# Mixed graph layers: one layer's masked products ahead of its last node sums, the next layer's product at the body's end, and a turned product in two column halves

**Trace summary.** The page is one execution under the profiler, slowest core; times in us unless marked ns, Lnnn a source line. Parts: engine busy times, 40 slices in busy tenths (PEclk is TensorE's granted clock), DMA queues, the critical chain, the costliest instruction groups (busy, mean ns, idle before and its releaser), DMA issues. The chain is left out here.

```text
span 10098.4 us, 185167 instructions
## 1 busy us (share of the span) xinstructions
PE 8366.4 (83%) x44721; PEld 4569.6 (45%) x44721; DVE 7297.1 (72%) x16727; ACT 2126.9 (21%) x5635; POOL 6774.5 (67%) x6446
## 2 busy tenths in 40 slices
PE   5888888886999999869999997666588888888888
PEld 3333333333444444534444444554155555555556
DVE  4666666666666666555555556887699999999996
ACT  1222222220000000001111110000244444444442
POOL 2777777774777777547777775775176666676663
PEclk9888888887999999879999999998688888888887
DMA  3222222223222222223333333221111111111111
GB/s 79 67 67 67 66 68 67 67 67 38 42 41 41 41 41 40 29 49 70 68 72 69 70 70 64 73 73 50 21 32 31 31 31 31 31 31 31 31 31 22
DMA packets 680821, 506.54 MB, mean 50 GB/s; under 512 B 376556, under 2 KB 519213, under 8 KB 680622
## 3 DMA queue, kind: packets, MB, share of 16 engines
q1 hardware_dynamic: 457710, 404.30, 15.0%
q0 software_dynamic: 192512, 99.64, 7.7%
q10 hardware_dynamic: 30528, 1.74, 0.2%
HBM read 436.89 MB, written 68.10 MB: 50 GB/s over the span
## 5 line engine op out<-in xcount | busy, mean ns | idle before, releaser
L515 POOL DMA_INDIRECT rows<-h_table,idx x3328 | 3492.1, 1049 | 1467.2 <-issue 895.1
L1322 POOL DMA_INDIRECT rows<-h_table,idx x1344 | 1353.2, 1007 | 634.3 <-issue 403.2
L953 POOL DMA_INDIRECT rows<-h_table,idx x1344 | 1382.3, 1029 | 508.9 <-issue 392.0
L1338 PE MATMUL banks<-big 128*128 128x512 bf16 x6300 | 1418.0, 380 | 74.3 <-DVE chosen L1452 55.8
L1865 PE MATMUL banks<-w2m,hid 128*128 128x384 f32 x3328 | 1385.3, 568 | 93.3 <-ACT hid L1822 91.0
L975 PE MATMUL banks<-big 128*128 128x512 bf16 x6300 | 1420.3, 380 | 0.0
L1338 PEld LDWEIGHTS banks<-big 128*128 128x128 bf16 x6300 | 603.2, 98 | 878.5 <-issue 213.6
L1865 PEld LDWEIGHTS banks<-w2m,hid 128*128 128x128 f32 x3328 | 712.8, 225 | 536.4 <-issue 191.4
L975 PEld LDWEIGHTS banks<-big 128*128 128x128 bf16 x6300 | 597.8, 99 | 689.3 <-issue 4.2
L488 PE MATMUL banks<-h_nm,ab_prod 128*128 128x64 f32 x3328 | 480.4, 290 | 509.8 <-DVE msg L1952 506.7
L806 DVE TENSOR_TENSOR_SCAN run<-keep,run,banks 32x512 f32<-32x512 f32 x415 | 525.5, 1266 | 490.3 <-PE banks L721 489.8
(11 more groups left out here) (256 smaller groups left out, 11756.8 us busy)
## 6 DMA issues: line engine op xcount, KB each, us to landing
rows<-h_table,idx POOLq DMA_INDIRECT x6016, 2.4
dst_b<-in_dst_row SPq DMA_DIRECT2D x416, 128.0 KB
z<-z_dram SPq DMA_DIRECT2D x416, 128.0 KB, 2.6
dist<-in_dist SPq DMA_DIRECT2D x416, 128.0 KB
feat<-in_eaT SPq DMA_DIRECT2D x752, 64.0 KB
z_dram<-z SPq DMA_DIRECT2D x336, 128.0 KB, 2.3
keep<-keep_dram SPq DMA_DIRECT2D x416, 64.0 KB
by_edge<-in_eaT SPq DMA_DIRECT2D x416, 64.0 KB
```

The lines of the kernel that those rows point to most:

```text
L515: pool.indirect_dma_start(out=rows_of(u, j), out_offset=None, in_=table, in_offset=bass.IndirectOffsetOnAxis(ap=idx[:, u // 2, (u % 2) * T ...
L953: pool.indirect_dma_start(out=rows[:, u, j, :], out_offset=None, in_=h1_table, in_offset=bass.IndirectOffsetOnAxis(ap=idx[:, u // 2, (u % ...
L1322: pool.indirect_dma_start(out=rows[:, u // 2, j, u % 2, :], out_offset=None, in_=h_table, in_offset=bass.IndirectOffsetOnAxis(ap=idx[:, u ...
L1338: last = pe.matmul(ps[4][:, :], table[:, k, g * P:(g + 1) * P], masks[:, g, :], start=(g == 0 and k == 0), stop=(g == GROUPS - 1 and k == 2))
```

**Timings so far.**

| | before |
|---|---|
| time, median of 3 runs | 10115.98 us (10113.9 to 10117.27) |
| profiled execution, its own time | 10100.2 us |
| profiled execution, span | 10098.4 us |
| TensorE (PE) busy over the span | 8366.4 us, 83% |
| VectorE (DVE) busy | 7297.1 us, 72% |
| GpSimd (POOL) busy | 6774.5 us, 67% |
| ScalarE (ACT) busy | 2126.9 us, 21% |
| mean granted TensorE clock | 0.909 |
| TensorE, 3000 to 3200 us (second layer) | busy 190.63 of 200 us, clock 1.00 |
| TensorE, 4800 to 5300 us (third layer) | busy 484.40 of 500 us, clock 1.00 |
| GpSimd, 4800 to 5300 us | busy 368.92 of 500 us |

**Task.**

```python
# second layer: sum over edges of the scaled source rows
msgs = h[src]
agg = jax.ops.segment_sum(msgs, dst, num_segments=n)
...
# third layer, its first product over edges, with the statistics for the next _bn
h = jnp.concatenate([x[row], edge_attr], axis=1)
h = _lrelu(_bn(h, m1_g1, m1_b1) @ m1_w1 + m1_c1)
h = _lrelu(_bn(h, m1_g2, m1_b2) @ m1_w2 + m1_c2)
```

**Change tried.** In the second layer, `collect` of the last slot is put ahead of that slot's `window_sums`; the other slots keep their order. In the third layer, `product` of pair 0 goes from after `collect` of slot 2 to after `collect` of slot 3, and the ScalarE and VectorE steps behind it (`add_const`, `pair_out`) go from slot 3 to slot 0 of the next body, on VectorE behind `choose`. The turned product of 64 outputs by 512 edges becomes two column halves that lie above each other in 128 partitions of one bank, 256 edges each: four matrix products in place of two, one activation, one leaky ReLU and one statistics instruction of 128x256 in place of 64x512, and two stores in place of one. The statistics of the upper halves are copied down by one more instruction at the end.

```diff
@@ second layer, TensorE
                         def unit(i, u):
                             later = not (isinstance(i, int) and i == 0)
+                            if u == BU - 1:
+                                collect(i, u)
                             pe.wait_ge(hots, MIX * i + u + 1)
                             pe.wait_ge(gathered[u], 16 * TJ * (i + 1))
                             window_sums(i, sum_slot(u), lambda j: [rows[:, u, j, :]], oh[:, u % 2])
...
-                            collect(i, u)
+                            if u < BU - 1:
+                                collect(i, u)
@@ third layer
-            zc_turn = local(own, "zc_turn", [64, U])
+            zc_turn = local(own, "zc_turn", [P, U // 2])
-            z1_turn = local(own, "z1_turn", [64, U])
+            z1_turn = local(own, "z1_turn", [P, U // 2])
...
-                        sp.dma_start(z1_dram[:, bass.ds((i * MIX + BU) * U, U)], z1_turn[:]).then_inc(stored[2], 16)
+                        for h in range(2):
+                            sp.dma_start(z1_dram[:, bass.ds((i * MIX + BU) * U + h * (U // 2), U // 2)],
+                                         z1_turn[h * 64:(h + 1) * 64, :]).then_inc(stored[2], 16)
@@ third layer, TensorE
-                        pe.matmul(ps[5][0:64, :], w_turn[:], chosen[:], start=True, stop=False)
-                        pe.matmul(ps[5][0:64, :], w_ea[:], ea_turn[:], start=False, stop=True).then_inc(turn_z, 1)
+                        o = [ps[5][h * 64:(h + 1) * 64, 0:U // 2] for h in range(2)]
+                        for h in range(2):
+                            pe.matmul(o[h], w_turn[:], chosen[:, h * (U // 2):(h + 1) * (U // 2)], start=True, stop=False)
+                        for h in range(2):
+                            last = pe.matmul(o[h], w_ea[:], ea_turn[:, h * (U // 2):(h + 1) * (U // 2)],
+                                             start=False, stop=True)
+                        last.then_inc(turn_z, 1)
...
-                        if u == 2:
+                        if u == BU - 1:
                             product(i, 0)
@@ third layer, ScalarE
-                        a.activation(zc_turn[:], ps[5][0:64, :], ACT.Identity, bias=const[0:64, :]).then_inc(turn_zc, 1)
+                        a.activation(zc_turn[:], ps[5][:, 0:U // 2], ACT.Identity, bias=const[:]).then_inc(turn_zc, 1)
                         if u == 0 and later(i):
+                            add_const(i - 1, 0)
                             copy(i - 1, 1)
...
-                        if u == 3:
-                            add_const(i, 0)
@@ third layer, VectorE
                         mask(i, u)
                         if u == 0 and later(i):
                             choose(i - 1)
+                            pair_out(i - 1, 0)
                         if u == 1 and later(i):
                             pair_out(i - 1, 1)
                         if u == 2 and later(i):
                             turn_out(i - 1)
-                        if u == 3:
...
-                                pair_out(i, 0)
...
+                    step(v.tensor_copy(st[0:64, both + pairs_low - 1:blocks, :], st[64:P, pairs_low:both, :]))
```

More of the change, by code:

```diff
@@ L1234, in build @@
             const = local(own, "const", [P, 1])
-            st = by_edge[:, 0:UNITS * 6].rearrange("p (n s) -> p n s", s=6)
             pairs_low, turns = 2 * MIXED - 1, MIXED - 1
+            blocks = 2 * (pairs_low + turns) - 1
+            st = by_edge[:, 0:blocks * 6].rearrange("p (n s) -> p n s", s=6)
             assert UNITS == MIX * (MIXED - 1) + 1 and pairs_low + turns + pairs_low - 1 == UNITS
@@ L1310, in _ @@
                     for k in range(3):
-                        sp.wait_ge(stored[k], (32 if k < 2 else 16) * MIXED)
+                        sp.wait_ge(stored[k], 32 * MIXED)
                 @block.gpsimd
@@ L1411, in unit @@
                             copy(i, 0)
-                        if u == 3:
-                            add_const(i, 0)
                     a.wait_ge(set_up, 1)
                     flow(a, unit, bodies=MIXED)
+                    add_const(MIXED - 1, 0)
                     copy(MIXED - 1, 1)
@@ L1467, in turn_out @@
                         if later(i):
-                            v.wait_ge(stored[2], 16 * i)
+                            v.wait_ge(stored[2], 32 * i)
                             v.wait_ge(turn_stats, i)
@@ L1473, in turn_out, with unit @@
                             v.wait_ge(turn_z1, i + 1)
-                            v.bn_stats(st[0:64, bass.ds(pairs_low + i, 1), :].rearrange("p a s -> p (a s)"),
+                            v.bn_stats(st[:, bass.ds(pairs_low + i, 1), :].rearrange("p a s -> p (a s)"),
                                        z1_turn[:]).then_inc(turn_stats, 1)
-                    def unit(i, u, whole=True):
+                    def unit(i, u):
                         mask(i, u)
@@ L1484, in unit @@
                             turn_out(i - 1)
-                        if u == 3:
-                            if whole:
-                                pair_out(i, 0)
-                            else:
-                                pair_out(i, 0, 64, LAST)
-                    flow(v, unit, last=lambda i, u: unit(i, u, False), bodies=MIXED)
+                    flow(v, unit, bodies=MIXED)
                     choose(MIXED - 1)
+                    pair_out(MIXED - 1, 0, 64, LAST)
                     pair_out(MIXED - 1, 1, 0)
@@ L1495, in _ @@
                     v.wait_ge(turn_stats, turns)
-                    step(v.tensor_copy(st[0:64, pairs_low + turns:UNITS, :], st[64:P, 0:pairs_low - 1, :]))
+                    both = pairs_low + turns
+                    step(v.tensor_copy(st[0:64, both:both + pairs_low - 1, :], st[64:P, 0:pairs_low - 1, :]))
+                    step(v.tensor_copy(st[0:64, both + pairs_low - 1:blocks, :], st[64:P, pairs_low:both, :]))
                     v.bn_aggr(cols[0:64, MEAN:MEAN + 2], st[0:64].rearrange("p a s -> p (a s)"))
```

**Outcome.** New time over old: 0.9835, so faster.

| | before | after |
|---|---|---|
| time, median | 10114.94 us | 9950.11 us (9944.14 to 9950.73, 4 runs) |
| ratio, 95% interval | | 0.9835 (0.9818 to 0.9852) |
| profiled execution, span | 10098.4 us | 9948.7 us |
| TensorE busy over the span | 8366.4 us, 83% | 8267.0 us, 83% |
| mean granted TensorE clock | 0.909 | 0.904 |

The account below looks back on a forecast made before the run. TensorE was taken to pace the third layer, with GpSimd's gathers capping the gain, and GpSimd the second (0 us). About 0.75 us of 84 bodies, 63 us, gave 10053 us, 8 times in 10 between 10030 and 10080.

Parts of the forecast that it names:

- TensorE's wait for `choose`, 57 us: Third layer, slot 0's masked products: the moved product of pair 0 fills the wait, 0.68 us of 84 bodies, 57 us.
- The halves: Third layer, turned products: if the two column halves overlap, up to 1.07 us of a body goes as well.
- GpSimd as a cap: Third layer: a body shrinks only 0.6 to 0.9 us before the 16 gathers set the time, 50 to 75 us.
- The second layer, 0 us give or take 10: Second layer, new order: GpSimd sets the time, TensorE waits for the next gather instead; 0 us, give or take 10.
- The way to a slower kernel, late masks of VectorE: Third layer, slot 2's masks made late: 1.5 us lost a body against 0.75 gained, about 10180 us; chance of slower 0.04.

**Why the prediction was wrong: a wait inside the gathers was taken for work.**

**The main cause.** The gain is TensorE's time in the third layer, its work and its wait for `choose`; TensorE sets the pace there before and after. A body there (from one `choose` to the next) fell from 21.73 to 20.04 us, and the layer became 137.9 us shorter, of 149.7 us between the two profiled spans. Each part was shown alone: with only the product of pair 0 moved behind the last masked products the kernel took 10037.2 us, 73 us less, and a body 20.88 us; with only the turned product in column halves 10042.4 us, 68 us less, and a body 20.89 us; with only the second layer's order 10091.7 us, 19 us less. Together that is 160 us, and the whole change brought 165.

**TensorE's wait for `choose`, 57 us: right, and somewhat short.** The prediction said that the moved product fills that wait, 0.68 us of a body. The wait is gone, and the layer with the move alone is 68 us shorter, 11 more than forecast. The 0.68 us are what the profile lists as idle, counted from the modelled end of the transposes ahead of the wait, 0.60 us after their start. Where nothing is waited for, the masked products behind such transposes start 0.44 us after them; with the wait it was 1.28 us. So the wait kept TensorE 0.84 us of a body, 71 us in 84.

**The halves: the size was named, and then left out of the sum.** The prediction allowed up to 1.07 us of a body if the halves, in different columns of the array, overlap. They do: four products of 256 edges take 1.30 us where two of 512 took 2.14, 0.84 us of a body or 71 us in 84, and the halves alone made the layer 67.5 us shorter. The Trainium skill, in "TensorEngine Tiling (Array Packing)", Theoretical Speedup, gives up to 2 times for a side of at most 64; here it was 2.14 over 1.30, 1.65 times, which agrees.

**The step that failed: GpSimd as a cap.** The prediction held that a body could shrink by only 0.6 to 0.9 us before the 16 gathers set the time, with or without overlap, and so put 0.75 us in place of 0.68 and up to 1.07; the body shrank by 1.69. It counted as spare only GpSimd's waits, and so took the gathers as they stood, 1.00 us each with 0.30 us between them, for work. That mean held a wait. In the timeline before, from 4700 to 5200 us, 286 of 370 gathers take 0.94 to 0.96 us. The other 84 all begin while VectorE is in an instruction: 40 in a scalar_tensor_tensor (the leaky ReLU, both inputs in SBUF), 40 in the masks' tensor_scalar, 4 in statistics. The 40 of the first kind begin 0.09 to 0.30 us into the leaky ReLU, take 1.21 to 1.42 us and end 0.81 to 0.83 us after it. One of them before:

```profile
4742.49 0.94 POOL L1322 DMA_INDIRECT rows<-h_table,idx  x1 [0.30 <-issue]
4743.63 0.69 DVE L1146 SCALAR_TENSOR_TENSOR z<-zc 128x512 f32<-128x512 f32 x1 [3.83 <-ACT zc L1396]
4743.74 1.41 POOL L1322 DMA_INDIRECT rows<-h_table,idx  x1 [0.31 <-issue]
...
4745.09 1.79 DVE L1444 TENSOR_SCALAR big<-code_row,group_code 128x512 bf16<-128x512 int16 x6
4745.45 1.05 POOL L1322 DMA_INDIRECT rows<-h_table,idx  x1 [0.30 <-issue]
4746.79 0.73 DVE L1146 SCALAR_TENSOR_TENSOR z_turn<-zc_turn 64x512 f32<-64x512 f32 x1
4746.81 0.94 POOL L1322 DMA_INDIRECT rows<-h_table,idx  x1 [0.30 <-issue]
```

The same instruction and its neighbours after:

```profile
4748.34 0.94 POOL L1328 DMA_INDIRECT rows<-h_table,idx  x1 [0.30 <-issue]
4748.99 0.69 DVE L1149 SCALAR_TENSOR_TENSOR z<-zc 128x512 f32<-128x512 f32 x1 [1.83 <-ACT zc L1407]
4749.59 0.95 POOL L1328 DMA_INDIRECT rows<-h_table,idx  x1 [0.30 <-issue]
```

Before, the gather begins 0.11 us into the leaky ReLU, is held, and ends 0.83 us after it (the next one begins among masks and takes 1.05 us); after, the leaky ReLU begins within one gather and is all but over when the next begins, and both take their 0.94 us. Not every overlap holds a gather: the last one of the rows before begins 0.02 us into a leaky ReLU (`z_turn`) and takes 0.94 us, as do all 22 in these 500 us that begin with one like this, and the runs don't show why. The Trainium skill, in "SBUF — State Buffer", Who interferes with whom, has VectorE and GpSimd share a pair of ports that is locked for a whole instruction: one of VectorE with two SBUF inputs holds up one of GpSimd that reads SBUF. The gathers read their indices (`idx`) there, and the ends of the 40 agree, the 22 do not. The Trainium skill infers there besides that making a DMA's descriptors needs only the write side of the pair, by which such an instruction would hold no gather; here it held 40, and the measurement decides.

Undisturbed, the gathers follow each other every 1.25 us, so that 16 take 20.0 us, where the prediction's cap comes to 20.8 to 21.1 us a body. At 21.73 us a body GpSimd had 1.8 us to spare; of these 1.0 us showed as longer gathers (16 times 0.06) and 0.8 us as gaps longer than 0.30 us, most of them waits for the transposes, and only the second was counted as spare. With the move alone, or the halves alone, a body of 20.9 us leaves 0.9 us, and all of it showed as longer gathers (1.00 us each) and none as a wait. After both, at 20.04 us, the gathers are 0.946 us. The lengthening follows the slack that TensorE leaves. That it is not a floor was shown by a run: with the move alone and 12 of the 16 gathers, the layer took 1756.2 us against 1760.6, and a body 20.88 us in both. That a gather which runs ahead drifts into VectorE's instructions and is held there, in place of a semaphore, is the reading that fits these numbers; no run moved the leaky ReLU by itself.

**The second layer, 0 us give or take 10: the pace-setter right, the size too small.** GpSimd sets the pace there, as said: with 12 of 16 gathers the stage was 1.03 us a body shorter in the one run made. Its new order took away the wait for `choose` (16.6 us in 800) and lengthened the wait for rows (20.8 to 30.2 us); timed alone it was worth 19 us, with an interval of 0.05 to 0.27% (5 to 27 us), of which the traces do not show the source. Here the longer gathers do cost time: before, from 3000 to 3800 us, they took 1.03 us each, with 0.30 us between them 21.3 us a body, which is the body's own length there; in the run with 12 of 16 gathers a body took 20.06 us.

```profile
L953 POOL DMA_INDIRECT rows<-h_table,idx x600 | 617.1, 1029 | 183.0 <-issue 173.6 <-PE banks L488 8.8 <-DMA idx<-in_src_t 0.6
```

**The way to a slower kernel, late masks of VectorE:** it did not come about; after the change no masked product waits for masks in the third layer, and VectorE itself waits there for the edge codes.

**What to carry to other kernels.**

A mean duration on an engine that is near the limit is not its floor: look at how the single instructions spread, and take the shortest common one as work and the rest as a wait until a run says otherwise. Leaving out part of the suspected engine's work, with the other engine's work whole, tells which of two nearly full engines sets the pace. Where TensorE sets the pace, a product with 64 outputs is worth trying as two halves above each other in the array's columns (here 0.84 us of a body for the pair of products), and the next independent product is worth putting into a wait of TensorE for a short step of another engine. What such a wait costs is read from start to start (here 0.84 us), since the listed idle time (0.68 us) begins at a modelled end. And of two savings on one engine, see whether they add up: a floor of another engine would not let them.

**What the runs showed of the hardware.**

A gather's issue on GpSimd took 0.94 us undisturbed and 1.21 to 1.42 us when it began 0.09 to 0.30 us into a leaky ReLU of VectorE (0.69 us, or 0.73 for the turned rows; both inputs in SBUF), ending 0.81 to 0.83 us after that; begun together with one, 0.01 to 0.02 us into it, it took 0.94 us. In the second layer single ones took up to 1.78 us in the rows from 3500 to 3522 us. In the third layer this cost nothing as long as TensorE was slower; the changed layer, at 20.04 us a body against 20.0 us of undisturbed gathers, has used that room up. Products with 64 outputs in different columns of the array ran at the same time: two pairs of 256 edges took 1.30 us, two single ones of 512 edges 2.14 us.
